# Input terms of a Mamba scan: one VectorE product for both halves of a state

**Profiler page.** One profiled execution on the slowest core, in us unless ns is written; L12 is line 12 of the kernel. 1 busy time (PEld: TensorE's weight loads), 2 busy tenths in 40 slices (PEclk: granted clock), 3 DMA queues, 4 the chain that ended last, 5 costly groups with the idle time before them and its releaser, 6 DMA issues.

```text
span 111.7 us, 1148 instructions; the slowest of 8 cores (108.6 to 111.7 us)
## 1 busy us (share of the span) xinstructions
PE 88.1 (79%) x257; PEld 39.6 (35%) x261; DVE 94.4 (84%) x150; ACT 72.4 (65%) x177; POOL 72.8 (65%) x102
## 2 busy tenths in 40 slices
PE   3999999987899849990199997855999934878860
PEld 2434443433453212340124342212438921213750
DVE  0263685875999999999999999999999999999950
ACT  0303316899999996999995789897400699990000
POOL 4070696808605989935998999999920678965500
PEclk9999589999999999999959999996569999999997
DMA  1798000003499000069993300400000000000011
GB/s 34 225 174 245 12 0 0 3 15 79 162 201 345 13 0 0 4 76 128 140 401 128 136 0 0 158 30 0 0 0 0 6 0 0 6 0 0 0 47 62
DMA packets 6071, 7.90 MB, mean 71 GB/s; under 512 B 2092, under 2 KB 3587, under 8 KB 6060
## 3 DMA queue, kind: packets, MB, share of 16 engines
q1 hardware_dynamic: 5752, 7.39, 26.0%
q10 hardware_dynamic: 308, 0.39, 1.1%
HBM read 7.47 MB, written 0.31 MB: 70 GB/s over the span
## 4 chain that ended last, share of the span: by engine, by line
issue 29%; POOL 23%; PE 20%; DVE 19%; ACT 4%; POOLq 0%; DVEq 0%
POOL hc L686 16%; PE bu L1125 6%; DVE bu L995 4%; DVE ring L1020 4%; PE bu L1083 4%; POOL w_input L595 3%; POOL soft L610 2%; PE y L1206 2%; DVE w_decay L1010 2%; PE bu L1142 2%; DVE dt L962 1%; DVE x_tok L874 1%; PE pre_bank L1287 1%; DVE dt L1053 1%; PE bu L1128 1%
## 5 line engine op out<-in xcount | busy, mean ns | idle before, releaser
L686 POOL TENSOR_TENSOR hc<-ring,C_all 128x512 f32<-128x512 f32 x30 | 38.9, 1313 | 10.2 <-DVE ring L1020 10.1
L1206 PE MATMUL y<-hc,early_s 128*128 128x512 f32 x60 | 35.1, 690 | 7.1 <-POOL hc L686 4.8
L1020 DVE TENSOR_TENSOR_SCAN ring<-ring,w_decay,bu 128x512 f32<-128x512 f32 x32 | 39.6, 1266 | 0.1
L763 ACT ACTIVATE ring<-dt,early_s 128x512 f32<-128x512 f32 x32 | 21.0, 710 | 1.2 <-POOL hc L686 1.2
L995 DVE TENSOR_TENSOR bu<-dtu,spread 128x512 f32<-128x512 f32 x32 | 20.3, 681 | 0.0
L1206 PEld LDWEIGHTS y<-hc,early_s 128*128 128x128 f32 x60 | 12.0, 215 | 19.9 <-POOL hc L686 13.4
L756 ACT ACTIVATE w_input<-dt,early_s 128x76 f32<-128x76 f32 (+7 forms) x32 | 12.7, 399 | 7.7 <-DVE w_decay L1010 7.7
L1098 PE MATMUL spread<-split_BC,pick 128*128 128x512 bf16 x12 | 4.9, 408 | 9.5 <-DVE bu L995 8.8
L1010 DVE TENSOR_TENSOR_SCAN w_decay<-w_decay,w_input 128x616 f32<-128x616 f32 (+2 forms) x3 | 10.3, 3425 | 0.0
L747 ACT ACTIVATE w_decay<-dt,early_s 128x56 f32<-128x56 f32 (+7 forms) x32 | 10.2, 399 | 0.0
L1098 PEld LDWEIGHTS spread<-split_BC,pick 128*128 128x128 bf16 x16 | 1.6, 104 | 19.7 <-DVE bu L995 16.8
(11 more groups left out here) (184 smaller groups left out, 145.7 us busy)
## 6 DMA issues: line engine op xcount, KB each, us to landing
C_all<-BC_rows SPq DMA_DIRECT2D x8, 512.0 KB, 9.1
late_s<-late SPq DMA_DIRECT2D x1, 704.0 KB
B_near<-BC_rows SPq DMA_DIRECT2D x1, 392.0 KB, 8.5
B_deep<-BC_rows SPq DMA_DIRECT2D x1, 300.0 KB, 5.7
x_tok<-x SPq DMA_DIRECT2D x1, 256.0 KB, 4.4
out<-x_tok SPq DMA_DIRECT2D x2, 128.0 KB, 2.7
B_near<-BC_rows SPq DMA_DIRECT2D x1, 224.0 KB, 5.0
early_s<-early ACTq DMA_DIRECT2D x1, 192.0 KB, 4.2
```

The lines of the kernel that those rows point to most:

```text
L686: pool.tensor_tensor(hc[:, k % HC_SLOTS, :], ring[:, k % RING, :], C_all[:, n % C_SLOTS, :], ALU.mult).then_inc(S["hc_done"], 1)
L763: act.activation(ring[:, k % RING, :], dt[:, h, OWN], ACT.Exp, scale=A[:, h * NS + s:h * NS + s + 1]).then_inc(S["dA_done"], 1)
L1020: dve.tensor_tensor_scan(ring[:, k % RING, :], ring[:, k % RING, :], bu[h][:, :], enters, ALU.mult, ALU.add).then_inc(S["h_done"], 1)
L1206: pe.matmul(y[k % DC][:, :], ident, hc[:, k % HC_SLOTS, :], start=False, stop=False, skip_group_check=True).then_inc(S["hc_used"], 1)
```

**Timings so far.**

| what | value |
|---|---|
| time, median (lowest to highest) | 113.5 us (113.06 to 114.15) |
| time of the profiled execution | 113.5 us |
| its span, slowest core | 111.7 us (cores 108.6 to 111.7) |
| VectorE (DVE) busy | 94.4 us, 84% |
| TensorE (PE) busy | 88.1 us, 79% |
| GpSimd (POOL) busy | 72.8 us, 65% |
| ScalarE (ACT) busy | 72.4 us, 65% |
| DVE scans L1020, 128x512, x32 | 39.6 us, 1266 ns each, 0.1 us idle before them |
| DVE input terms L995, 128x512, x32 | 20.3 us, 681 ns each, 0.0 us idle before them |

**Computes.**

```python
dt = softplus(einsum('blr,dr->bld', dt_r, W_dt) + b_dt)
def step(h, inp):
    dt_t, u_t, B_t, C_t = inp
    dA = exp(dt_t[..., None] * A)
    h = dA * h + (dt_t * u_t)[..., None] * B_t[:, None, :]
    return h, einsum('bds,bs->bd', h, C_t)
```

**Modification.** The two `bu` banks become one tile over two PSUM banks. From the second state on, one VectorE product of 128x1024 writes the input terms of both halves; the row of B is read twice through an axis that is repeated. It waits for the last scan of the state before (`DC * n` with `DC` = 2), and counts `bu_done` up by two when it is finished. The first state keeps its two products.

```diff
-        bu = [bank("bu%d" % c) for c in range(DC)]
+        bu_both = ctx.enter_context(nc.psum_tensor("bu", [P, DC, T], F32))
+        bu = [bu_both[:, c, :] for c in range(DC)]
...
             def input_term(k):
                 s, h = state_of(k)
                 n = k // DC
-                if k < DC:
-                    dve.wait_ge(S["dtu_done"], k + 1)
+                dve.wait_ge(S["dtu_done"], k + 1)
                 if h == 0:
                     dve.wait_ge(S["spread_done"], n + 1)
-                if n:
-                    dve.wait_ge(S["h_done"], k - DC + 1)
                 dve.tensor_tensor(bu[h][:, :], dtu[:, h, :], spread[n % 2][:, :], ALU.mult).then_inc(S["bu_done"], 1)
+
+            def input_terms(n):
+
+                dve.wait_ge(S["spread_done"], n + 1)
+                dve.wait_ge(S["h_done"], DC * n)
+                over_halves = spread[n % 2][:, :].rearrange("p (o t) -> p o t", o=1).broadcast_to([P, DC, T])
+                dve.tensor_tensor(bu_both[:, :, :], dtu[:, :, :], over_halves, ALU.mult).then_inc(S["bu_done"], DC)
...
-                if k % DC == 0:
+                if k == 0:
                     for h in range(DC):
-                        input_term(k + h)
+                        input_term(h)
+                elif k % DC == 0:
+                    input_terms(k // DC)
                 if k in first_of:
                     window_scan(first_of[k])
```

**Effect.** Slower: a run takes 3.8% more time than it did.

The change makes the kernel slower: 118.16 us (116.66 to 118.67) against 113.38 us for the kernel before, a ratio of 1.038 with a 95% interval of 1.034 to 1.042, which is 4.3 us on 113.38 us. The ratio compares fast runs with fast runs, and the medians of all runs lie 4.8 us apart. The two profiled executions (113.5 and 118.4 us) lie 4.9 us apart. The runs do not touch the predicted range of 114.2 to 116.2 us.

The account below looks back on a forecast made before the run. VectorE was taken to bound the changed stretch. 11 x 0.07 - 3 x 0.05 + 10 x 0.12 gave about plus 1.8 us on 113.5; predicted 115.2 us, range 114.2 to 116.2.

Parts of the forecast that it names:

- VectorE sets the end: In the changed stretch, VectorE's scans and input terms have 0.1 us of idle time, so a state's cost moves the end.
- The wide product saves about 0.05 us of issue: In each changed state, one 1024-column product takes an estimated 1.20 us, saving some 0.05 us in issue.
- One that waits starts 0.03 us past the end of the one before: Between product and scan: a waiting instruction starts 0.03 us past its forerunner's end; an independent one about 0.08 us before.
- strongest way to the other side: Changed states: cheaper wide columns or waits costing only 0.03 us leave 113.4 us; chance of within 1%: 0.2.

**Why the prediction was wrong.**

It had the direction and the cause of the loss, mis-sized one term and left out another. The forecast was 115.2 us (its sum, 1.8 us on 113.5 us, gives 115.3), because the wide product waits for the scan just ahead of it and the scan waits for the whole product, on an engine with no idle time. Measured are 118.16 us.

**VectorE sets the end: held for most of the loss.** The stretch from the first input term to VectorE's last products with C grew from 74.74 to 78.50 us on the slowest core, 3.8 of the 4.9 us between the two profiled executions.

**The wide product saves about 0.05 us of issue: held.** It takes 1,225 ns against the estimate of 1.20 us, and where nothing waits for it the next instruction starts 1.12 us later, against 1.17 us for two narrow ones.

**"One that waits starts 0.03 us past the end of the one before": this step failed.** The 0.03 us came from the product of dt and u ahead of the loop, where the instruction itself carries the wait that ends last. In the changed loop that wait stands in a separate wait instruction ahead of the product and of the scan, and the gap is 0.13 us. A plain state, with nothing else between its products and scans, so grew by 0.41 us, from 3.53 to 3.94 us, where 0.19 us had been counted: product to scan takes 1.36 us instead of the 1.24 us forecast, first scan to next product 2.58 instead of 2.48 us. There are 11 places where a scan follows the product at once and 11 where the product follows a scan at once (the forecast dropped the last of these, in front of 0.21 us of idle time): 11 x 0.19 + 11 x 0.22 = 4.5 us. Given back are 3 x 0.05 us where a window scan follows the product, 0.3 us in the durations of the three long window scans (1.62, 2.30 and 6.05 us instead of 1.73, 1.66 and 6.89 us) and those 0.21 us of idle time, which are gone; that leaves the 3.8 us measured.

**This is the main cause, and it was shown.** The kernel before with its narrow products and only the two waits of the change took 118.07 us, as long as the changed kernel: the waits cost the time, not the wide form. The changed kernel with the same dependencies, but with each late wait carried by its instruction, had gaps of 0.03 to 0.04 us, 3.75 us a state and 115.22 us. That is 1.8 us over the kernel before by its ratio of 1.016, as much as the forecast had added up from gaps of 0.03 us. So about 1.8 us of the loss are the dependences as such, which end the overlap of 0.08 us between neighbours, and about 2.5 us of the 4.3 us are gone when the late wait is carried: 1.7 us of them on VectorE's stretch.

**The end of the kernel was not in the sum.** On the slowest core the stretch from VectorE's last products with C to the first addition into the output took 2.03 us where it took 1.22 us, as TensorE's granted clock there was 0.76 and not 1.00. Three of the other cores in that execution had the 1.23 us of before; the other four had 1.33 to 2.24 us, but their clock averaged 0.80 to 0.81 over the whole span, against 0.88 to 0.92 on the rest, and pairs of cores at 0.80 to 0.81 also stand in runs of the kernel before, so their ends can't be put down to the change. With the narrow products and the same waits one core, the slowest, had 2.03 us, again at 0.76; with the late wait carried no core had more than 1.24 us. The 0.8 us are seen and not isolated: no run kept the clock up with all else unchanged. The 0.6 us more behind that addition, up to the store of the output, stay unexplained.

**Two rival readings.** The forecast's strongest way to the other side, that a wait costs only its 0.03 us and the saved issues pay for it, was out: even with the wait carried the overlap is lost and the kernel is 1.6% slower. The other reading counts instructions and not waits: by that the change would have saved 15 x 0.05 = 0.75 us, an estimate from the 1.12 us of the wide product and the 1.17 us of two narrow ones. It lost 4.3 us, and the gaps show why: an independent neighbour starts 0.08 us before the end, one with a carried wait 0.03 us after it, one behind a separate wait 0.13 us after it.

**What to carry to other kernels.**

On an engine that never idles, merging two instructions saves one issue (0.05 us here) and can make its neighbours wait for each other (0.12 to 0.15 us each with a carried wait, 0.22 to 0.24 us with a separate one); look at what stands directly ahead of and behind the merged instruction before counting instructions. If a wait for the forerunner can't be avoided, let the instruction carry the wait that ends last and put the ones long met in front of it: here that gave 2.5 us of 118 by the ratios, 2.9 us by the medians. Read the price of a wait from an instruction of the same kind that is released in the same way, not only from any dependent pair.

**What the runs showed of the hardware that was not expected.**

A wait that VectorE's instruction carries costs 0.03 to 0.04 us from the end of its forerunner to its start; the same dependence held by a separate wait instruction costs 0.10 to 0.13 us. A separate wait that was over 0.42 us before the scan cost nothing that shows: the scan at 36.87 of the kernel before stood behind one and still started 0.09 us before the end of the products ahead. In the traces the scans, the product of dt and u and, where it counted up by one, the wide product carried the wait that the source writes first; where it counted up by two, the product carried none.

A scan with one input in PSUM took 1.25 to 1.28 us in all 32 places of the kernel before and of the changed one; with both inputs in SBUF it took up to 2.36 us on the slowest core, and GpSimd's products beside it went from 1.31 to 1.95 us in the mean. The kernel with that input in SBUF and the wide product issued one state ahead was 20% slower than the kernel before.
